# Cross-attention over 8192 context rows: two heads' maxima formed beside the values, then 15 quads in each head at regular places

### Which function is being tuned?

```python
qm = split_heads(q @ Wq.T + bq)          # q: layernorm of x, 512 x 512
km = split_heads(k @ Wk.T + bk)          # k: the context, 8192 x 512
vm = split_heads(v @ Wv.T + bv)          # v: the context
scores = einsum('bnlh,bnph->bnlp', qm, km) / sqrt(HEAD_DIM)
scores = where(mask, scores, MASK_FILL)
attn = softmax(scores, axis=-1)
out = einsum('bnlp,bnph->bnlh', attn, vm)
return out @ Wo.T + bo
```

### What was edited?

Both first heads' 32 quads are now formed beside the values, where it was 19 quads. In each head 15 quads follow, three in each twelve tiles (2 BEFORE, 5 BEHIND, 8 BEHIND), where it was 16 at places of a list. The head after next is worked on, so the row of maxima has two buffers, `turn` stands at tile 58, and the loads of the leading halves come at other places of the queue.

```diff
--- before.py
+++ after.py
@@ -394,10 +394,9 @@
     GROUPS = -(-TILES // 3)
     LAG = 3
     BEFORE, BEHIND = 0, 1
-    MAXIMA_AT = [(1, BEFORE), (5, BEFORE), (8, BEHIND), (11, BEFORE), (14, BEHIND), (20, BEFORE), (23, BEHIND), (29, BEFORE),
-                 (32, BEHIND), (38, BEFORE), (41, BEFORE), (44, BEHIND), (50, BEFORE), (54, BEFORE), (57, BEFORE), (62, BEFORE)]
-    TURN_AT, OUT_AT, LAST_AT = (54, BEHIND), (10, BEFORE), (50, BEFORE)
-    BEGUN = sum(at > LAST_AT for at in MAXIMA_AT)
+    MAXIMA_AT = [(12 * g + at, place) for g in range(5) for at, place in ((2, BEFORE), (5, BEHIND), (8, BEHIND))]
+    TURN_AT, OUT_AT = (58, BEHIND), (10, BEFORE)
+    AHEAD = 2
     SPLIT_AT = [24, 30, 36, 42]
 
     def denominator_tile(group):
@@ -422,10 +421,10 @@
 
         if at not in MAXIMA_AT:
             return []
-        count = QUADS + n * QUADS + BEGUN + MAXIMA_AT.index(at)
+        count = AHEAD * QUADS + n * len(MAXIMA_AT) + MAXIMA_AT.index(at)
         return [divmod(count, QUADS)] if count < XH * QUADS else []
 
-    before = [divmod(i, QUADS) for i in range(QUADS + BEGUN)]
+    before = [divmod(i, QUADS) for i in range(AHEAD * QUADS)]
 
     def beside(j, t):
 
@@ -467,7 +466,7 @@
         m = buffers(nc, ctx, "xa", k=([P, KRING, QLEN], F32R), km=([P, 2, WIDE, BANK], F32R), bias=([P, WIDE, 4, BANK], BF16),
                     v=([P, 2, TILES, XD], F32), q=([P, 2, S], F32R), qm=([P, 2, S], F32R),
                     p=([P, RING, 2 * BANK], F32), sums=([P, 2, 2 * BANK], F32), ones=([P, XD], F32),
-                    mx=([P, 2, QB, WIDE], F32), row=([P, QB, P], F32R), unit=([P, P], F32R), o=([P, S], F32), den=([P, 2, QB], F32))
+                    mx=([P, 2, QB, WIDE], F32), row=([P, 2, QB, P], F32R), unit=([P, P], F32R), o=([P, S], F32), den=([P, 2, QB], F32))
 
 
         hi, lo = (m["k"][:, 1:KRING].rearrange("p s c -> p (s c)")[:, i * CTX // 2:(i + 1) * CTX // 2].rearrange("p (b k c) -> p b k c", b=2, k=KT)
@@ -523,6 +522,9 @@
                 sp.wait_ge(s["vout"], (j + 1) * NC4)
                 sp.dma_start(scr["v"][j].rearrange("h p c -> p h c"),
                              formed[:, j % 2].rearrange("p h c e -> p h (c e)")).then_inc(v_stored[j % 2], 16)
+                if j == VF - 6:
+                    sp.wait_ge(s["found"], QUADS)
+                    load_leading(2)
                 if j == VF - 3:
                     for stored in v_stored:
                         sp.wait_ge(stored, 16 * VT // 4)
@@ -536,15 +538,15 @@
             load_k(3)
             load_k(4)
             for n in range(XH):
-                if n + 2 < XH:
-                    sp.wait_ge(s["found"], (n + 1) * QUADS)
-                    load_leading(n + 2)
                 if n + 1 < XH:
                     if n > 0:
                         sp.wait_ge(s["pv"], n * GROUPS)
                     for half in range(2):
                         load_v(n + 1, half)
                 for q in range(1, QUARTERS + 1):
+                    if q == 1 + n * QUARTERS // len(MAXIMA_AT) and n + AHEAD + 1 < XH:
+                        sp.wait_ge(s["found"], (n + AHEAD) * QUADS)
+                        load_leading(n + AHEAD + 1)
                     quarter = n * QUARTERS + q + QUARTERS
                     if quarter < XH * QUARTERS:
                         sp.wait_ge(s["scored"], (quarter - KRING + 1) * (TILES // QUARTERS))
@@ -580,7 +582,7 @@
                 pe.wait_ge(s["maxed"], n + 1)
                 out = slot_bank("turn", n)
                 for qb in range(QB):
-                    last = nc.tensor.matmul(out[:, qb * P:(qb + 1) * P], m["row"][:, qb, :], m["unit"][:], start=True, stop=True)
+                    last = nc.tensor.matmul(out[:, qb * P:(qb + 1) * P], m["row"][:, n % 2, qb, :], m["unit"][:], start=True, stop=True)
                 last.then_inc(s["turned"], 1)
 
             def outputs(n):
@@ -754,7 +756,7 @@
                                                accum_out=m["mx"][:, n % 2, qb, c:c + 1]).then_inc(s["looked"], 1)
                 if idx == QUADS - 1:
                     dve.wait_ge(s["looked"], (n + 1) * QUADS)
-                    nc.vector.tensor_reduce(m["row"][:, :, 3 * XD + 1], m["mx"][:, n % 2], AX_X, ALU.max).then_inc(s["maxed"], 1)
+                    nc.vector.tensor_reduce(m["row"][:, n % 2, :, 3 * XD + 1], m["mx"][:, n % 2], AX_X, ALU.max).then_inc(s["maxed"], 1)
 
             def give(n):
                 dve.wait_ge(s["folded"], n + 1)
```

### What did one profiled run look like?

How to read it: one execution, slowest core, us unless ns; L and a number is a source line. 1 busy time by engine, 2 the same in 40 slices (tenths; PEclk the granted TensorE clock), 3 DMA queues, 4 the chain that set the end, 5 groups by cost and what they waited for, 6 DMA issues and landing times. The chain is left out here.

```text
span 1789.5 us, 23804 instructions; the slowest of 8 cores (1773.5 to 1789.5 us)
## 1 busy us (share of the span) xinstructions
PE 1692.3 (95%) x8947; PEld 985.3 (55%) x8947; DVE 1160.1 (65%) x1203; ACT 970.8 (54%) x1578; POOL 810.8 (45%) x361
## 2 busy tenths in 40 slices
PE   6999979999999999999999999999798997799999
PEld 5777757775333333333333333333586655588887
DVE  5865615444777777777777777774543785677776
ACT  3433323333676666666666666667432553267665
POOL 0100000002999999998999999997500111100000
PEclk9999989998999999999999999999899999799999
DMA  8799979657634554543545443340175423299995
GB/s 263 236 260 260 312 190 246 177 170 171 149 90 104 121 120 112 120 95 85 125 111 128 113 111 88 96 102 28 53 257 179 118 59 110 108 316 327 329 328 188
DMA packets 171383, 293.17 MB, mean 164 GB/s; under 512 B 14146, under 2 KB 92866, under 8 KB 157890
## 3 DMA queue, kind: packets, MB, share of 16 engines
q1 hardware_dynamic: 171268, 291.65, 57.5%
HBM read 230.44 MB, written 61.16 MB: 163 GB/s over the span
## 5 line engine op out<-in xcount | busy, mean ns | idle before, releaser
L752 DVE CUSTOM_DVE_ANT_0 ps<-ps,xa_bias 128x2048 f32<-128x2048 f32 x256 | 588.6, 2299 | 251.8 <-PE ps L567 251.7
L740 POOL TENSOR_TENSOR xa_sums<-xa_p,xa_sums 128x1024 f32<-128x1024 f32 x294 | 700.3, 2382 | 76.0 <-ACT xa_p L719 40.0
L719 ACT ACTIVATE xa_p<-ps 128x512 f32<-128x512 f32 x1024 | 543.7, 599 | 264.7 <-PE ps L612 261.9
L628 PE MATMUL ps<-xa_p,xa_v 128*32 128x512 f32 x2048 | 381.0, 618 | 0.0
L630 PE MATMUL ps<-xa_p,xa_ones 128*32 128x512 f32 x704 | 376.5, 617 | 0.0
L612 PE MATMUL ps<-xa_q,xa_k 98*128 98x512 f32 x1024 | 349.9, 441 | 1.0 <-ACT xa_q L688 0.7
L612 PEld LDWEIGHTS ps<-xa_q,xa_k 98*128 98x128 f32 x1024 | 169.7, 192 | 274.9 <-ACT xa_p L719 216.4
L740 POOL TENSOR_TENSOR xa_sums<-xa_p 128x1024 f32<-128x1024 f32 x16 | 38.1, 2382 | 368.5 <-ACT xa_p L719 368.5
L567 PE MATMUL ps<-xa_km,xa_qm 32*128 32x512 f32 x1024 | 130.6, 499 | 18.5 <-DVE xa_mx L752 18.5
L1643 DVE TENSOR_TENSOR ex_w_lo<-m_parts,ex_w_hi 128x2048 fp32r<-128x2048 f32 x62 | 141.5, 2282 | 0.0
L649 PE MATMUL ps<-w_hi,xa_k 128*128 128x512 f32 x480 | 123.3, 400 | 12.9 <-DVE xa_k L773 12.9
(11 more groups left out here) (234 smaller groups left out, 2171.6 us busy)
## 6 DMA issues: line engine op xcount, KB each, us to landing
m_parts<-in_w_gate_up SPq DMA_DIRECT2D x64, 1024.0 KB, 7.7
xa_k<-scr_k SPq DMA_DIRECT2D x192, 256.0 KB
c_raw<-in_ctx SPq DMA_DIRECT2D x31, 1024.0 KB, 12.6
xa_km<-scr_k SPq DMA_DIRECT2D x64, 256.0 KB, 5.5
xa_v<-scr_v SPq DMA_DIRECT2D x32, 512.0 KB, 7.8
scr_k<-proj_khi SPq DMA_DIRECT2D x15, 1024.0 KB, 13.7
scr_k<-proj_klo SPq DMA_DIRECT2D x15, 1024.0 KB, 17.3
scr_v<-xa_p SPq DMA_DIRECT2D x15, 1024.0 KB, 6.5
```

The lines of the kernel that those rows point to most:

```text
L628: nc.tensor.matmul(g["ps"][j * XD:(j + 1) * XD, O, :], m["v"][:, n % 2, tile, :], weights(n, tile), start=(group == 0), stop=(tile + 3 >= ...
L719: nc.scalar.activation(m["p"][:, pair % RING, tile % 2 * BANK:(tile % 2 + 1) * BANK], g["ps"][:, SCORES + slot_of["score", n, tile] % SBAN ...
L740: nc.gpsimd.tensor_tensor(mine, m["p"][:, pair % RING, :], mine if i > 1 else m["p"][:, (n * PAIRS + on_pool[n][0]) % RING, :], ALU.add).t ...
L752: nc.vector.tensor_tensor_reduce(out=products, in0=products, in1=m["bias"][:, c].rearrange("p r x -> p (r x)"), scale=1.0, scalar=-3.0e38, ...
```

### What were the times without the change?

| what | value |
|---|---|
| time, median of 3 runs | 1789.5 us (1787.63 to 1789.72) |
| the profiled execution's own time | 1791.3 us |
| its span on the slowest core | 1789.5 us |
| the spans of the eight cores | 1773.5 to 1789.5 us |
| PE busy | 1692.3 us, 95% |
| DVE busy | 1160.1 us, 65% |
| ACT busy | 970.8 us, 54% |
| POOL busy | 810.8 us, 45% |
| L752, the look at a quad | 256 of 2299 ns; 251.8 us idle before them |
| L567, a quad's matmuls | 1024; 18.5 us idle before them, released by L752 |
| L740, sums on GpSimd | 294 of 2382 ns; 76.0 us idle before them |
| L773, low halves of the context | 15 of 2289 ns |

### What was predicted before the run?

The prediction took TensorE to set the pace in the score stage, with quads waiting for VectorE's read. It summed 27 - 3 + 6 = 30 us more, so 1820 us, range 1804 to 1829.

### Faster or slower?

Change in run time: +2.0%.

The changed kernel takes 1826.5 us (median of 5 runs, lowest 1820.2), the kernel before 1789.5 us. The ratio is 1.0196, 95% interval 1.0181 to 1.0211: 35 us slower. The ratio leaves out executions in which one die ran at a lower clock than the other; they are why the median lies above the profiled execution's 1822.0 us (span 1820.2 us).

A forecast was written before the change was run, and what follows sets the result against it.

The forecast's parts named there:

- A distance of one group of scores and one of values is too short: Heads: with only these between quads, 2.40 us of work, the closest start to start is 2.97 us, 0.57 us idle.
- Five short distances in a head instead of two, 47 more waits, 27 us: Heads: about 74 waits on VectorE's read instead of 27, each 0.58 us, so 27 us more.
- 3 us back for groups of scores no longer cut: Heads: a quad cuts scores apart once less in each head, for which 3 us was taken off.
- Moving 13 quads costs nothing in itself: Values' stage against heads: each moved quad costs 0.44 us there and saves 0.44 us in the heads, net nothing.
- 6 us of new waits beside the values: Values' stage: steps with a quad hardly exceed 2.97 us and VectorE's 2.29 us subtraction delays looks; 6 us, an estimate.
- GpSimd does not take the pace: Score stage: TensorE sets the pace with bursts nearly without idle time; GpSimd, next busiest, still pauses.
- The slow stretch behind the outputs: Heads, rival: it goes with tile 11's quad, saving 21 us; values' stage hides its quads; 1790 us; chance of same 0.05.

### Why was the prediction right, and which of its terms were off?

The main cause of the loss: at the regular places three quads (each four matmuls of TensorE that fill the one set of four banks) stand in each twelve tiles, and one of the three distances between them is shorter than the time until VectorE has read the banks (its look), so TensorE stands idle. In the heads it waited 73 times for a look, 42.4 us in all, where it was 31 times and 18.4 us (averages of the eight cores): 24 of the 35 us. The rest is dearer quads and new waits in the stage that forms the values (13.1 us more there, against 5.7 us saved in the heads) and some 6 us from a lower clock, while the other stages took some 2 us less. With the places of the list before put back into the changed kernel and all else kept, the time was 1.0015 of before instead of 1.0196; with the regular places (and the turn at tile 58) alone put into the kernel before, 1.0148. With VectorE reading half of each quad in the changed kernel all these waits were gone, and the heads took 832.5 us instead of 868.6.

The averages of the eight cores' traces, in us. "Half clock" is the time at a granted clock of 0.5 in the heads, summed over windows of 1 us. By this reckoning half of it is lost, an estimate.

| kernel | values' stage | heads | waits for a look, heads | half clock, heads | mean span |
|---|---|---|---|---|---|
| before | 182.3 | 844.3 | 18.4 (31) | 35.4 | 1781.8 |
| changed | 195.4 | 868.6 | 42.4 (73) | 48.3 | 1817.6 |
| changed, old places | 195.5 | 834.2 | 18.4 (30) | 23.1 | 1782.1 |
| before, new places | 182.7 | 869.2 | 42.2 (74) | 37.5 | 1804.4 |
| changed, half a look | 191.8 | 832.5 | 0 | 55.2 | 1776.2 |

Point by point:

- **A distance of one group of scores and one of values is too short.** Right. The quad takes 0.44 us, its look 2.30, and the closest distance of two quads is 2.97 us; the two groups and the quad fill 2.40. On the changed kernel's slowest core all 73 waits in the heads stand at such a distance, 0.57 to 0.67 us long. The Trainium skill, "Trainium Kernel Development and Optimization", section Best Practices, says that "TensorE tiling speeds up compute but not PSUM evacuation"; the trace agrees: four matmuls on 32 rows each fill four banks in 0.44 us, and VectorE needs 2.30 us to read them. The Trainium skill, "Perfetto Trace Analysis", section Optimization Strategy, takes the same gap repeated on the engine that should be saturated as a sign that buffers may be short; that fits here, for there is one set of four banks, though no run had a second.
- **Five short distances in a head instead of two, 47 more waits, 27 us.** Right in kind, a little high in size: 42 more waits, 24 us. The 27 waits counted before came from a stretch of 700 us, not from all of the heads, where there were 31.
- **3 us back for groups of scores no longer cut.** Hardly to be seen. Waits (+24.0), 13 fewer quads (-5.7) and the clock (+6.5) make 24.8 us, and the heads grew by 24.3. Between the changed kernel with the old places and the one with the new places, waits (+24.0) and clock (+12.6) make 36.6 us and the heads grew by 34.4, so at most 2 us came back.
- **Moving 13 quads costs nothing in itself: 0.44 us each there, 0.44 us less here.** This term was wrong. Where the values are formed a quad costs 0.70 us, since the steps ahead of it and behind it get 0.09 and 0.18 us longer. Thirteen of them are 9 us, for 5.7 us saved in the heads. With half a look nearly all waits there were gone (0.6 us left) and the stage was still 9.5 us longer than before, which confirms the price. The Trainium skill, "TensorEngine Tiling (Array Packing)", section Key Properties, says that a change of the tiling mode drains the engine. The longer steps fit: the values' matmuls use all 128 rows, a quad 32 at a time, so it cuts a run in two. In the heads most quads stand where scores and values change over anyway. No run took the change of mode away, so this reason is argued, the 0.70 us measured.
- **6 us of new waits beside the values.** Right in kind, too high in size: the waits were 4.2 us against 0.4, so 3.8 us more, four or five of up to 1 us. On the slowest core each stood where the look had to wait for VectorE's subtraction of 2.29 us, as was feared. The rest was misread: the forecast took a step as 2.63 us from 228 matmuls in 50 us, but 24 of these are the quads'. A step takes 2.72 us alone and 2.95 between two quads, 3.39 with its quad, so all other quads there had more room than thought.
- **GpSimd does not take the pace.** Right for this kernel: on its slowest core the outputs of a head begin 3.6 to 4.0 us behind GpSimd's last sum for it (the last two heads apart), and with the look halved the heads fell by 36 us with the same sums to do. But GpSimd is close: with half a look TensorE began the outputs within 0.11 us of the end of that sum in 10 of 16 heads on the slowest core, and stood idle 5.7 us in six of them.
- **The slow stretch behind the outputs would go with the quad at tile 11, as the way to no change.** It did not go. The time at half clock in the heads rose from 35.4 to 48.3 us, some 6.5 us of loss that the forecast did not have. The 21 us of this way were also too many: on the slowest core before, half clock followed 8 of the 16 outputs, and all of it in the heads, 35.4 us on the average, costs some 18 us.

The sum, 27 - 3 + 6 = 30 us, came near 35 us in part by luck: the waits were put 3 us too high in the heads and 2 us too high beside the values, while the dearer quads there (9.3 us, less 5.7 saved) and the clock (6.5 us) were left out. The predicted 1820 us is 5 us below the 1.0196 of before. What remains open is why the clock was low for longer in the changed kernel: it does not follow the waits for a look (37.5 us at half clock with 42 us of waits in the kernel before with the new places, 55.2 us with none in the kernel with half a look).

### What carries over to other kernels?

Where two engines hand one buffer to and fro, count the work between each two uses, in whole bursts, and compare it with the full round trip: 2.97 us here, of which 0.56 us pass from the start of the quad's matmuls to the start of the look, 2.30 in the look and 0.11 until the next quad. Twelve tiles hold eight bursts (groups of scores or of values) here, and three distances without a wait need three bursts each, nine in all, so with quads at the boundaries of groups one distance has a wait. In time it is as tight: the work of twelve tiles with its three quads is 8.94 us (9.51 us less the wait of 0.57), three round trips are 8.91. The old list had fewer waits, for it cut groups at a few places and had the outputs and the turn between quads that stood close. A burst of small matmuls is cheapest where two kinds of matmul change over anyway, and dearer inside a long run of one kind, here 0.44 and 0.70 us.

### What did the runs show of the hardware?

TensorE's granted clock drops to half, 1.2 GHz, for short stretches behind the `outputs`, where the engine had done 16 small matmuls of 33 and 1 columns. Timeline of PE after: the last two bursts of the outputs, then the same groups that take 0.63 and 0.96 us at full clock; below it a window behind the outputs, with a granted clock of 0.50.

```profile
718.63 0.39 PE L597 MATMUL ps<-all_fold,xa_o 128*128 128x33 f32 x2
718.86 0.36 PE L599 MATMUL ps<-xa_ones,xa_sums 128*128 128x1 f32 x2
719.08 0.48 PE L614 MATMUL ps<-xa_q,xa_k 98*128 98x512 f32 x1
719.49 1.07 PE L630 MATMUL ps<-xa_p,xa_v 128*32 128x512 f32 x3
...
721.36 1.64 PE L614 MATMUL ps<-xa_q,xa_k 98*128 98x512 f32 x3
```

```profile
719.50:721.50 2.00, 2.00 (x10) 0.34 (x9) 0.56 (x2) 0.60 (x1) 1.23 (x1) 0.50 0.00 0
```

It happens behind some outputs and not behind others (9 of 16 on this core), and once more at the start of the first head, behind three waits of 0.5 to 0.7 us: 13.7 us on this core. That the small matmuls bring it about is not shown, as no run left them out. Kernels of nearly the same work differ: 23.1 us at half clock in the heads of the changed kernel with the old places, 48.3 with the new ones, 55.2 with half a look. That is up to 16 us of time that no wait shows. It also sets cores apart: with half a look one core had 48.4 us at half clock and heads of 829.9 us, another 68.3 us and heads of 838.1. A difference of 1% between two kernels like these should be checked against it before a cause is named.
